# The second layer norm's scale and shift move from VectorE to ScalarE, in a kernel of scans on one core

### What is the reference?

```python
h = _layernorm(x) * (1 + ca) + sa
x = x + ga * _attn(h)        # a state-space layer: conv, softplus, a scan over 512 tokens with 16 states x 256 channels
h = _layernorm(x) * (1 + cb) + sb
x = x + gb * _ffn(h)         # each token goes to the one of 8 experts with the largest router logit

def _layernorm(x, eps=1e-5):
    m = jnp.mean(x, -1, keepdims=True); v = jnp.var(x, -1, keepdims=True)
    return (x - m) / jnp.sqrt(v + eps)

def _ssm_step(h, dt_t, u_t, B_t, C_t):       # one step of the scan, per state and channel
    h = exp(dt_t * A) * h + dt_t * u_t * B_t
    return h, sum(h * C_t)                   # the sum is over the 16 states
```

### Which lines change?

```diff
@@ GpSimd, vector_done
                 if k == 10:
                     if prepare:
                         pool.wait_ge(s_diag, PAIRS * (i + 1) + 2)
-                    if finish:
-                        pool.wait_ge(s_xn2, i)
                 if k == 11 and finish:
                     pool.wait_ge(s_used, 16 * i)
@@ ScalarE, finish_part
                 if k == 9.5:
                     inverse_std(f, mv2, rstd2, s_mv2, s_lnv2, s_rstd2)
+                if k == 11:
+                    if not known(f, 1):
+                        act.wait_ge(s_scat, 16 * TT * f)
+                    apart(act)
+                    normalise(f, x1, h2[:, :, 0:D], rstd2, shift2, s_shift2, s_xn2)
                 if k == 12:
@@ VectorE, finish_part
                 if k == 10.5:
                     shifts(f, mv2, rstd2, shift2, s_rstd2, s_shift2)
-                if k == 11:
-                    apart(dve)
+                if k == 11.5:
                     if not known(f, 1):
                         dve.wait_ge(s_scat, 16 * TT * f)
-                    dve.wait_ge(s_shift2, f + 1)
-                    for t in range(TT):
-                        last = dve.tensor_scalar(h2[:, t, 0:D], x1[:, t, :], rstd2[:, t:t + 1], shift2[:, t:t + 1],
-                                                 ALU.mult, ALU.add)
-                    last.then_inc(s_xn2, 1)
-                if k == 11.5:
-                    dve.wait_ge(s_xn2, f + 1)
-                    if not known(f, 1):
                         dve.wait_ge(s_used, 16 * f)
                     dve.tensor_copy(h2[:, :, D:HEAD].bitcast(I32), number[:, :].unsqueeze(2)).then_inc(s_number, 1)
                     dve.wait_ge(s_number, f + 1)
```

### What does the profiler show before the change?

The page is one execution under the profiler, slowest core; times in us unless marked ns, Lnnn a source line. Parts: engine busy times, 40 slices in busy tenths (PEclk is TensorE's granted clock), DMA queues, the critical chain, the costliest instruction groups (busy, mean ns, idle before and its releaser), DMA issues.

```text
span 1068.5 us, 25214 instructions
## 1 busy us (share of the span) xinstructions
PE 734.4 (69%) x9124; PEld 639.7 (60%) x9124; DVE 955.8 (89%) x1525; ACT 614.2 (57%) x813; POOL 676.7 (63%) x289
## 2 busy tenths in 40 slices
PE   3457577676867677667667776777666732799995
PEld 1246466465746556555556566656565621799995
DVE  2499999999999999999999999999999964588885
ACT  4778587757776677657676757576643210233431
POOL 1067676666886687668666866786678343266665
PEclk9779879988888898989786977888887865799998
DMA  2400220042124112411240143114201626454542
GB/s 66 160 17 6 100 85 21 22 139 65 51 64 147 45 50 77 151 55 40 86 154 28 47 118 114 36 47 138 85 23 50 206 75 203 112 137 130 136 134 65
DMA packets 79614, 93.17 MB, mean 87 GB/s; under 512 B 8144, under 2 KB 64800, under 8 KB 79520
## 3 DMA queue, kind: packets, MB, share of 16 engines
q1 hardware_dynamic: 73120, 74.44, 23.6%
q0 software_dynamic: 6400, 17.34, 4.5%
HBM read 66.79 MB, written 20.77 MB: 82 GB/s over the span
## 4 chain that ended last, share of the span: by engine, by line
DVE 59%; issue 14%; PE 14%; DMA 3%; SPq 3%; ACT 3%; DVEq 2%; POOL 2%; POOLq 0%; ACTq 0%
DVE h L1073 42%; PE y L1362 3%; PE drive L1423 3%; PE y L1436 3%; DVE stat L886 2%; DVE late_w L897 2%; DVE e_dt L910 1%; DVE h L990 1%; POOL sorted_d L547 1%; DMA h<-mod_rows_d 1%; DMA decay<-sorted_d 1%; DVE du_parts L932 1%; DVE dt L915 1%; SPq L475 1%; DVE e_dt L973 1%
## 5 line engine op out<-in xcount | busy, mean ns | idle before, releaser
L599 POOL TENSOR_TENSOR h<-h,c_rep 128x2048 f32<-128x2048 f32 x125 | 510.2, 4082 | 278.5 <-DVE h L1073 80.3
L1073 DVE TENSOR_TENSOR_SCAN h<-decay,drive 128x512 f32<-128x512 f32 x512 | 580.3, 1197 | 10.4 <-PE drive L1343 8.1
L660 ACT ACTIVATE decay<-dt,a_neg 128x1024 f32<-128x1024 bf16 x256 | 278.9, 1144 | 82.5 <-DVE h L1073 82.1
L1362 PE MATMUL y<-ident_f,h 128*128 128x128 f32 x2048 | 320.1, 323 | 0.8 <-DVE h L1079 0.5
L1362 PEld LDWEIGHTS y<-ident_f,h 128*128 128x128 f32 x2048 | 295.9, 171 | 12.3 <-issue 5.2
L1343 PE MATMUL drive<-late_w,duT 64*128 64x64 bf16 x4096 | 109.8, 201 | 211.3 <-DVE h L1073 204.8
L1343 PEld LDWEIGHTS drive<-late_w,duT 64*128 64x128 bf16 x4096 | 81.9, 101 | 254.3 <-DVE h L1073 217.1
L621 POOL DMA_INDIRECT out<-h2T,ids x72 | 90.1, 1251 | 66.1 <-DVE h2T L1173 49.3
L547 POOL DMA_INDIRECT sorted_d<-h,slot_i x64 | 66.7, 1042 | 39.8 <-DMA h<-mod_rows_d 17.1
L847 ACT ACTIVATE u<-drive 128x512 f32<-128x512 f32 x72 | 43.0, 597 | 84.5 <-PE drive L1423 84.5
L1423 PE MATMUL drive<-decay,c_rep 128*128 128x128 f32 x576 | 69.1, 279 | 0.7 <-ACT decay L838 0.7
(11 more groups left out here) (149 smaller groups left out, 825.6 us busy)
## 6 DMA issues: line engine op xcount, KB each, us to landing
c_rep<-c_rows_d SPq DMA_DIRECT2D x64, 512.0 KB, 6.2
decay<-sorted_d SPq DMA_DIRECT2D x72, 128.0 KB
decay<-sorted_d SPq DMA_DIRECT2D x72, 64.5 KB
x_sb<-x_in SPq DMA_DIRECT2D x9, 512.0 KB, 4.0
x<-x_in SPq DMA_DIRECT2D x8, 512.0 KB, 6.1
h<-x SPq DMA_DIRECT2D x8, 512.0 KB, 3.9
h<-mod_rows_d SPq DMA_DIRECT2D x16, 256.0 KB, 11.8
late_w<-w_fc_in SPq DMA_DIRECT2D x8, 256.0 KB, 5.6
```

Of the source, the lines that this page charges most:

```text
L599: pool.tensor_tensor(hk, hk, c_rep[:, pair, :, :], ALU.mult).then_inc(s_hc, 1)
L660: last = act.activation(decay[:, DECAY_SLOT[k], s, :], dt[:, half, :], ACT.Exp, scale=a_neg[:, half, 2 * pair + s:2 * pair + s + 1])
L1073: last = dve.tensor_tensor_scan(h[:, k % H_RING, s, t0], decay[:, DECAY_SLOT[k], s, t0], pairs[:, :, s], 0.0, ALU.mult, ALU.add)
L1362: last = pe.matmul(y[:, b, q * P:(q + 1) * P], h[:, k % H_RING, s, t0:t0 + P], ident_f[:, :], start=first and q == 0, stop=final and q == ...
```

### How fast was the old version?

| | before |
|---|---|
| median of 3 runs, us | 1069.81 (1069.79 to 1070.85) |
| profiled execution, us / its span, us | 1070.26 / 1068.5 |
| VectorE (DVE) busy, us | 955.8 (89%) |
| TensorE (PE) busy, us | 734.4 (69%) |
| GpSimd (POOL) busy, us | 676.7 (63%) |
| ScalarE (ACT) busy, us | 614.2 (57%) |
| chain that ended last, by engine | DVE 59%, issue 14%, PE 14%, ACT 3% |

### Faster or slower?

New time over old: 0.9908, so faster.

The changed kernel takes 1061.09 us (median, 1058.17 to 1061.31), against 1070.33 us (1069.79 to 1071.25) for the kernel before in the same comparison: ratio 0.9908, 95% interval 0.9896 to 0.992. That is 9.2 us less. The forecast was 14.3 us less, in a range that holds the measured time.

A forecast was written before the change was run, and what follows sets the result against it. VectorE was taken to bound the kernel where the change acts, busy 101 of 103 us a full turn. 1069.8 - 13.9 (scan turns) + 1.0 (ScalarE) - 1.5 (turn without scans) = 1055.4; predicted 1055.5 us, 8 in 10 between 1051 and 1062.

The forecast's parts named there:

- 1.98 us a turn: Full turn, VectorE: without the eight tensor_scalar, scan 11 starts when the diagonal products end, 619.67 in place of 621.65.
- GpSimd's product of step 10 starts earlier, which is worth nothing by itself: GpSimd's product of scan step 10 in a turn: its earlier start was given no gain in the forecast.
- seven turns counted alike: Turns with both a scan and a finish part: each gains 1.98 us, 7 x 1.98 = 13.9 us.
- the sum: Whole kernel: 1069.8 - 13.9 + 1.0 - 1.5 = 1055.4 us.
- the rival: ScalarE's 3.2 us delay softplus and later decays, some 2.5 us a turn, about 1073 us; slower by over 0.2%: 0.02.
- ScalarE's slack: just used up, with 1 us in all given back: ScalarE before VectorE's softplus input: 3.2 us more work moves it to 629.0, asked for at 629.1; 1 us lost overall.
- about 1.5 us off: Turn without scans: ScalarE needs 3.2 us where VectorE's eight take 5.12 us behind GpSimd's memset; about 1.5 us saved.

### Why was the prediction right in sign and in its main term, and 5 us too hopeful?

**What makes the kernel 9.2 us faster.** In each turn over a chunk, VectorE runs 16 scans in a fixed order, and the eight tensor_scalar that normalise the chunk stood between scan 10 and scan 11. VectorE is busy nearly all the time while the scans run. Without the eight, scan 11 follows VectorE's products for the diagonal matrices at once, some 2 us earlier in each of six full turns: in the profiled executions the changed kernel goes from 1.10 us behind the kernel before to 10.04 us ahead over these turns, which is 11.1 us. The forecast had 1.98 us a turn from the timeline of one turn, and that held for scan 11. A part of it is lost again elsewhere in some turns, at most 0.7 us in one, where VectorE waited for TensorE.

**The step that failed: "GpSimd's product of step 10 starts earlier, which is worth nothing by itself", and seven turns counted alike.** GpSimd multiplies the states of each scan step by C, in products of 4.1 us. The change also took from the product of step 10 its wait for the normalised chunk, and that was worth much, in both directions. Some of VectorE's instructions don't run beside such a product: one that comes after the product has begun stands still until it has ended.

- In the last turn with scans no next chunk is prepared, so the wait for its diagonal matrices isn't there either, and nothing stands between GpSimd's products of steps 9 and 10. VectorE's shift, 0.17 us of work that makes the bias of the normalisation, was held by one product before (2.50 us) and by two after (6.73 us). The changed kernel lost 1.33 us in this turn, where the forecast had a gain of 1.98: 3.3 us of the missing 5. With a wait for the shift put between the two products the shift took 2.68 us, that turn gained 2.6 us, and the kernel took 14.6 us less than before in place of 9.2.
- In the full turns the removal was needed. With the old wait kept beside the move the kernel was only 2.5 us faster than before, for the product then starts later and VectorE's cast of the token numbers, held by it, takes 1.9 us in place of 0.14 (2.7 us in one turn).
- Taken from the kernel before, with the tensor_scalar still on VectorE, the same wait is missed by 27.2 us: the product begins among the eight and they take 5.9 us in place of 2.13.

The row that would have told it was in the trace of before: the shift of 2.50 us in the last turn with scans. The forecast read one full turn and multiplied by seven. Six turns at 1.98 and a seventh at 1.98 - 4.1 make 9.8 us, not 13.9. That the measured time still lies in the stated range, 0.9 us from its upper end, is luck as far as this step goes, for neither the sum nor the rival had a term for it.

The Trainium skill, "SBUF — State Buffer", section "Who interferes with whom", says that VectorE and GpSimd share one pair of SBUF ports as an exclusive lock: a VectorE instruction with two SBUF inputs contends with a GpSimd instruction that reads SBUF, one in a two-port mode (which copy, cast and tensor_scalar can enter) with any, and one with at most one SBUF input outside these modes with none. By that rule the traces agree in each case: the shift and the multiplication (two SBUF inputs) and the tensor_scalar and the cast were held; the scans, with one input in PSUM, ran beside the products at 4.54 us for four. Of the other direction, a product held by VectorE, the traces show none: GpSimd's products take 4.05 to 4.12 us in all of them. The section also says that ScalarE never waits on anyone, and here it ran 3.18 us through GpSimd's memset that held VectorE's cast for 3.45.

**ScalarE's slack: just used up, with 1 us in all given back.** The mechanism held. ScalarE's eight take 3.18 us, and VectorE's softplus input, which ScalarE makes behind them, came 0.17 us ahead of its use in the tightest of the six full turns and 0.8 to 0.9 us in the others. With ScalarE's eight done twice VectorE waited 15.3 us for that input in place of 1.7 (all of it ahead of the full turns), and the kernel took 1076.1 us. So 0.2 to 0.9 us a turn is all that is left of the slack. The 1 us that the forecast took off for this didn't show: in no full turn of the changed kernel did VectorE wait for that input.

**The turn without scans: "about 1.5 us off".** ScalarE needed 3.18 us where VectorE, held by GpSimd's 5.25 us memset, had needed 5.12, so 1.94 us. The lead grew by 1.82 us there.

**What is left.** Some 3 us of the difference arose where the change does nothing: 1.1 us before the first full turn, and 1.9 us in the last stage, which from its first matmul to the end took 153.0 us before and 154.9 after. The six full turns, and the turn without scans with what hangs on it, brought 0.9 us more than their terms in the forecast. TensorE's speed differs in both places. Around 26 us the same fifteen matmuls took 4.78 us before and 5.54 after:

```profile
25.56 4.78 PE L1233 MATMUL side<-xin,conv_diag 128*128 128x512 bf16 x15
```

```profile
25.38 5.54 PE L1227 MATMUL side<-xin,conv_diag 128*128 128x512 bf16 x15
```

From 26 to 38 us the granted clock of TensorE was 1.00 before and 0.94 after, and in 47 us from just before the last stage's first matmul it was 0.94 and 0.91. The clock's two levels are 1.2 and 2.4 GHz, and in the traces of the two kernels it changes between them at other places of the program. Four further variants of the kernel, whose programs are the same up to there, reached the scan of 113.89 us between 0.77 us later and 0.63 us earlier than the kernel before, so this much differs between executions without the change. In the last stage the clock alone doesn't order them: the kernel with the old wait kept took 154.1 us there at a granted clock of 0.97, the kernel before 153.0 at 0.96. So the cause of these 3 us stays open; that they are chance and no effect of the change was not tested. Four runs of the changed kernel lie between 1058.17 and 1061.31 us.

### What carries over to other kernels?

Before a wait is taken from an engine, ask what it kept apart, not only what data it guarded, and look at the first and last turns by themselves: where a loop's edges drop other waits, the one removed may have been the last. An instruction of a few elements that lasts microseconds in one turn and less than 0.5 us in the others, as the 2.50 us shift here, was held by another engine, and that row named the risk in advance. When work moves to an engine that is 60% busy, what counts is how far ahead of its use the next result comes, in the tightest turns and in the common ones.

### What did the runs show of the hardware that was not expected?

How little it takes to lose microseconds: behind GpSimd's products a shift of 128x8 elements lasts 6.73 us, and a cast of 128x8 elements 1.9 us in five turns and 2.7 in a sixth. And a row of short instructions is no protection: GpSimd's product began while the first of eight tensor_scalar ran that follow one another, and the longest of the eight then lasted 4.1 us, in each of six turns.
